# Attention values gathered with the value block stationary and the tokens streaming, in two column tiles of TensorE

## The chip, the cores and the metric

One core of one Trainium2 chip runs the whole program. The metric is the device time of one execution in microseconds (us). Five instruction streams run beside each other and meet at semaphores: TensorE (PE, matmuls), VectorE (DVE), ScalarE (ACT), GpSimd (POOL) and SyncE (SP, which starts the DMAs).

## What is computed

One layer of a small language model over a batch of 8 sequences of 512 tokens, model width 256, 16 heads of 16, hidden width 1024. The only input that differs by token is a nesting level from 0 to 31, so every token's row is one of 32 embedding rows.

```python
levels = _compute_levels(token_ids, NUM_LEVELS)      # 0..31, a clipped running sum
h = level_emb[levels] * SCALE
q, k, v = jnp.split(_layernorm(h) @ w_attn, 3, axis=-1)          # 16 heads of 16
wei = softmax(causal(einsum('bhqd,bhkd->bhqk', q, k) * hs ** -0.5))
h = h + einsum('bhqk,bhkd->bhqd', wei, v) @ w_proj
# then the quantised feed-forward part
h1 = bit_linear(_layernorm(h), w1)                   # 256 -> 1024
h1 = silu(depthwise_conv1d(h1, conv_w, conv_b))      # 3 taps along the tokens
h = h + bit_linear(h1, w2)                           # 1024 -> 256
```

## The kernel before

Attention over 512 keys collapses to attention over 32 levels. For each sequence b the kernel holds `expo[r]`, 128 partitions x 4 blocks x 512 tokens: block c holds four heads times 32 levels, and the value is exp(score - max) times how often the level has occurred so far. A row of attention output is then a product of `expo` with a small block-diagonal matrix of the 32 levels' values, divided by the head's sum.

The steps of one sequence b, by function:

- `spread_levels` (PE), `mark_levels` (DVE, L1255), `put_count` (ACT): one-hot levels and their counts. `score_rows` (PE, L361) and `find_max` (DVE, L1264), four of each: the row maxima; `negate_max`, `turn_max`, `put_max` turn them. `score_cols` (PE, L381 and L382) and `exponent` (ACT, L720): the exponentials. `weigh` (POOL): times the counts.
- `gather_values` (PE, L398), once for each of four token tiles t: four matmuls with 128 tokens of `expo` stationary and the 68 columns of `v_blk` (64 values, 4 ones for the sums) streaming. The result has tokens on the partitions.
- `normalise` (DVE, L1281 and L1284), once for each t: the reciprocal of the 16 sums of each token and a multiplication of the 256 values.
- `turn_y` (PE, L408), twice: four transposes each, and `put_yt` (ACT, L726) copies the result to `y_t`, features on the partitions.
- `project` (PE, L419 and L421), twice: w_proj on `y_t`, plus the embedding row. `put_h1` (ACT, L732) copies it to `h1`.
- `row_stats` and `variance` (DVE), `root` (POOL), `layer_norm` (ACT, L742), `find_amax` and `invert_amax` (DVE), `scale_up` and `round_up` (ACT, L748 and L755), `quantise`, `high_part`, `low_part` (POOL): the second layer norm and the rounding to 8 bits, then a transposing DMA.

The order on every engine is written out by hand. After a prologue, `attend(i, par)` is called on each engine for i = 0 to 4 and works on four sequences at once: values and projection of sequence i + 1, score columns of i + 2, score rows of i + 3, normalisation of h1 of i. What follows is called the mixed stage here (about 104 to 140 us): the last two sequences' attention is written out in between the first matmuls of the feed-forward part (`expand`, PE L518) and their convolution taps (`left_outer` and `right_outer` on DVE, L1416 and L1426; `left_tap` and `middle_tap` on ACT, L822 and L831). After that only the feed-forward part runs, in `feed`, once for each sequence. There the longest DVE instruction is `find_top` (L1436, 4.4 us).

f32 matmuls appear in the profile as two records each, f16 and bf16 matmuls and f32 transposes as one. The convolution of the last hidden block (`convolve`, L529 to L531) streams 512 f32 columns through a full 128 x 128 f32 weight.

Of the kernel before, what the change touches and what calls it, by code (L numbers as in the profile page):

```python
# [14 lines left out]
P = 128  # L15
# [84 lines left out]
def build(nc, x, level_emb, w_attn, w_proj, w1, conv_w, conv_b, w2, cf, ck, out):  # L100
    with ExitStack() as ctx:
# [50 lines left out]
        v_blk = sb("v_blk", [P, SC, QH * HD + QH], F32)  # L152
# [18 lines left out]
        rden = sb("rden", [P, TT, H], F32)  # L171
        y_norm = sb("y_norm", [P, 2, TT, D], F32)
        y_t = sb("y_t", [P, 2, 2, DC, P], F32)
# [19 lines left out]
        def pair(r, q):  # L193
# [24 lines left out]
            neg_psum neg_ready score_cols exp_ready half_weighted weighted y_psum rden_ready y_ready yt_psum yt_ready h1_psum h1_ready  # L218
# [69 lines left out]
        def _(pe):  # L288
# [96 lines left out]
            def gather_values(b, r, t):  # L385

                if t == 0:
                    if b == 0:
                        pe.wait_ge(s["half_weighted"], 1)
                    pe.wait_ge(s["weighted"], 2 * b + 1)  # L390
                    wait(pe, s["yt_ready"], 2 * b - 1)
                elif t == 1:
                    wait(pe, s["yt_ready"], 2 * b)
# [8 lines left out]
            def turn_y(b, r, u):  # L402

                pe.wait_ge(s["y_ready"], TT * b + 3 + u)
                for t in range(2):
                    for j in range(DC):
                        n = (t * DC + j) * P
                        mm = nc.tensor.transpose(bank[4 + u][:, n:n + P], y_norm[:, r, 2 * u + t, j * P:(j + 1) * P],  # L408
                                                 ident)
                mm.then_inc(s["yt_psum"], 1)  # L410

            def project(b, u):

                pe.wait_ge(s["yt_ready"], 2 * b + u + 1)
                wait(pe, s["h1_ready"], 2 * (b - 1) + u + 1)
                for t in range(2):
                    n = (2 * u + t) * P
                    o = bank[6 + u][:, t * D:(t + 1) * D]
                    nc.tensor.matmul(o, at(onehot, b, slice(n, n + P)), emb_tab[:, :], start=True, stop=False)  # L419
                    for j in range(DC):  # L420
                        mm = nc.tensor.matmul(o, y_t[:, u, t, j, :], wp[:, j, :], start=False, stop=(j == DC - 1))  # L421
                mm.then_inc(s["h1_psum"], 1)

            def attend(i, par):
# [5 lines left out]
                for half in range(2):  # L430
                    for t in (2 * half, 2 * half + 1):
                        if live[1]:
                            gather_values(i + 1, 1 - par, t)
# [6 lines left out]
                if live[1]:  # L440
                    turn_y(i + 1, 1 - par, 0)
                    turn_y(i + 1, 1 - par, 1)
# [41 lines left out]
            gather_values(0, 0, 0)  # L484
            gather_values(0, 0, 1)
            turn_max(2)
            gather_values(0, 0, 2)
            gather_values(0, 0, 3)
            turn_y(0, 0, 0)
            turn_y(0, 0, 1)  # L490
            pe.wait_ge(s["wscaled"], 1)
# [42 lines left out]
            def turn_top(b):  # L534
# [3 lines left out]
                if b == 0:  # L538
                    pe.wait_ge(s["yt_ready"], 2 * B)
# [75 lines left out]
            gather_values(B - 2, 0, 2)  # L615
            gather_values(B - 2, 0, 3)
            expand(0, 4)
            expand(0, 5)
            turn_y(B - 2, 0, 0)
            expand(0, 6)  # L620
            turn_y(B - 2, 0, 1)
            project(B - 2, 0)
            project(B - 2, 1)
            gather_values(B - 1, 1, 0)
            expand(0, 7)
            gather_values(B - 1, 1, 1)
            expand(1, 0)
            gather_values(B - 1, 1, 2)
            expand(1, 1)
            convolve(0)  # L630
            gather_values(B - 1, 1, 3)
            turn_y(B - 1, 1, 0)
            expand(1, 2)
            turn_y(B - 1, 1, 1)
            expand(1, 3)
            expand(1, 4)
            project(B - 1, 0)
# [31 lines left out]
        def _(act):  # L669
# [16 lines left out]
            nc.scalar.activation(v_blk[:, :, QH * HD:], head4.unsqueeze(1).broadcast_to([P, SC, QH]),  # L686
                                 ACT.Copy).then_inc(s["v_ready"], 1)
# [33 lines left out]

            def put_yt(b, u):

                act.wait_ge(s["yt_psum"], 2 * b + u + 1)
                wait(act, s["h1_psum"], 2 * (b - 1) + u + 1)
                nc.scalar.activation(y_t[:, u, :, :, :].rearrange("p t c k -> p (t c k)"), bank[4 + u][:, :],  # L726
                                     ACT.Copy).then_inc(s["yt_ready"], 1)
# [36 lines left out]
            def attend(i, par):  # L764
# [12 lines left out]
                for u in range(2):  # L777
                    if live[1]:
                        put_yt(i + 1, u)
# [28 lines left out]
            for u in range(2):  # L808
                put_yt(0, u)
# [30 lines left out]
            def silu(b, r, q):  # L840

                if b < 2:
                    act.wait_ge(s["y_psum"], TT * (B - 1 + b))
# [95 lines left out]
            put_yt(B - 2, 0)  # L939
            left_tap(0, 5)  # L940
            put_yt(B - 2, 1)
# [22 lines left out]
            put_yt(B - 1, 0)  # L964
# [5 lines left out]
            put_yt(B - 1, 1)  # L970
# [230 lines left out]
        def _(dve):  # L1201
# [74 lines left out]
            def normalise(b, r, t):  # L1276

                w = QH * HD + QH
                view = bank[4 + t % 2][:, 0:SC * w].rearrange("p (c w) -> p c w", w=w)
                dve.wait_ge(s["y_psum"], TT * b + t + 1)  # L1280
                V.reciprocal(rden[:, t, :].rearrange("p (c j) -> p c j", j=QH),  # L1281
                             view[:, :, QH * HD:]).then_inc(s["rden_ready"], 1)
                dve.wait_ge(s["rden_ready"], TT * b + t + 1)
                V.tensor_tensor(y_norm[:, r, t, :].rearrange("p (c j d) -> p c j d", j=QH, d=HD),  # L1284
                                view[:, :, 0:QH * HD].rearrange("p c (j d) -> p c j d", d=HD),
                                rden[:, t, :].rearrange("p (c j) -> p c j", j=QH).unsqueeze(3).broadcast_to([P, SC, QH, HD]),
                                ALU.mult).then_inc(s["y_ready"], 1)
# [54 lines left out]
            def attend(i, par):  # L1342
# [9 lines left out]
                if live[1]:  # L1352
                    normalise(i + 1, 1 - par, 0)
                    normalise(i + 1, 1 - par, 1)
                if live[3]:
                    mark_levels(i + 3)
                if live[1]:
                    normalise(i + 1, 1 - par, 2)
                    normalise(i + 1, 1 - par, 3)
# [43 lines left out]
            for t in range(TT):  # L1403
                normalise(0, 0, t)
# [108 lines left out]
            normalise(B - 2, 0, 0)  # L1513
            normalise(B - 2, 0, 1)
# [4 lines left out]
            normalise(B - 2, 0, 2)  # L1519
            right_outer(0, 2)  # L1520
            normalise(B - 2, 0, 3)
# [7 lines left out]
            normalise(B - 1, 1, 0)  # L1529
            variance(B - 2)  # L1530
            normalise(B - 1, 1, 1)
# [3 lines left out]
            normalise(B - 1, 1, 2)  # L1535
            left_outer(1, 1)
            right_outer(1, 1)
            normalise(B - 1, 1, 3)
# [68 lines left out]
```

## Time and profile before

| | |
|---|---|
| median of 3 runs | 258.87 us (258.86 to 258.98) |
| the profiled execution | 258.75 us, of which the span 257.0 us |
| PE busy | 238.7 us (93% of the span) |
| DVE busy | 219.6 us (85%) |
| ACT busy | 209.9 us (82%) |
| POOL busy | 171.6 us (67%) |
| granted TensorE clock | 1.00 of full speed throughout |
| chain that ended last | PE 55%, DVE 21%, ACT 12% of the span |

The span is the time between the first and the last instruction that the profile shows; 1.75 us lie around it. A busy share is an average over the stages. Matmuls are pipelined and their ends are modelled, so that PE's busy time overstates how full it is.

### The profile page before, as it was taken

The numbers are of one execution on the slowest core, as the hardware profiler recorded it, in microseconds if no ns is written. First come the engines' busy times: TensorE is split into PE (matmuls) and PEld (weight loads), VectorE is DVE, ScalarE is ACT, GpSimd is POOL, SyncE is SP. The second block draws the span as 40 slices with busy tenths as digits, with TensorE's granted clock in tenths as the row PEclk, the third lists the DMA queues.
The fourth block names the chain that finished last, engine by engine and source line by source line (L and its number), as shares of the span: only waits on it lengthen the run. The fifth ranks groups of instructions, "written<-read, shape, count | busy, mean of one in ns | idle before, by whom it ended". The sixth has DMA issues, their size and how long they took to land.

```text
span 257.0 us, 4255 instructions
## 1 busy us (share of the span) xinstructions
PE 238.7 (93%) x1383; PEld 151.4 (59%) x1391; DVE 219.6 (85%) x384; ACT 209.9 (82%) x362; POOL 171.6 (67%) x159
## 2 busy tenths in 40 slices
PE   7879999999999999999999787989989898998985
PEld 4633587676767676567666444554645555464863
DVE  4888889787877777575899989999999999999976
ACT  5756856777777777899999999999999999999720
POOL 3053605597988888498575977768778484886950
PEclk9999999999999999999999999999999999999999
DMA  5900000004040404001304040021200102020044
GB/s 180 380 0 3 1 0 3 1 0 84 0 82 4 83 0 82 3 1 27 57 0 82 3 83 1 0 52 33 82 1 21 65 0 82 3 82 0 18 150 163
DMA packets 22230, 12.26 MB, mean 48 GB/s; under 512 B 17232, under 2 KB 21584, under 8 KB 21952
## 3 DMA queue, kind: packets, MB, share of 16 engines
q1 hardware_dynamic: 22208, 11.99, 17.0%
q8 instruction: 11, 0.18, 0.3%
q14 instruction: 11, 0.09, 0.1%
HBM read 3.60 MB, written 4.19 MB: 30 GB/s over the span
## 4 chain that ended last, share of the span: by engine, by line
PE 55%; DVE 21%; ACT 12%; issue 8%; DMA 1%; SPq 1%; ACTq 0%; DVEq 0%; another core or an unknown queue 0%
PE bank L421 11%; PE bank L398 11%; DVE r L1436 10%; PE bank L518 9%; ACT hid L855 5%; PE bank L382 4%; ACT pre L831 4%; PE bank L361 3%; PE bank L570 3%; PE bank L408 3%; PE bank L381 3%; PE bank L541 2%; DVE pre L1416 2%; PE bank L419 2%; DVE pre L1426 1%
## 5 line engine op out<-in xcount | busy, mean ns | idle before, releaser
L518 PE MATMUL bank<-xs_t,w1t 128*128 128x512 f16 x256 | 60.9, 379 | 1.1 <-ACT hid L863 0.9
L1426 DVE SCALAR_TENSOR_TENSOR pre<-bank,cws,pre 128x511 f32<-128x511 f32 x56 | 39.9, 740 | 4.1 <-ACT pre L831 3.8
L831 ACT ACTIVATE pre<-bank,cb,cws 128x512 f32<-128x512 f32 x56 | 42.6, 794 | 0.8
L1127 POOL TENSOR_TENSOR pre<-pre,wa 128x511 f32<-128x511 f32 x24 | 30.0, 1273 | 19.5 <-DVE pre L1426 19.4
L518 PEld LDWEIGHTS bank<-xs_t,w1t 128*128 128x128 f16 x256 | 24.0, 98 | 30.2 <-issue 4.7
L1067 POOL TENSOR_TENSOR hid<-hid,count 128x1024 f32<-128x1024 f32 x15 | 35.1, 2358 | 7.8 <-ACT hid L720 7.8
L1436 DVE TENSOR_REDUCE r<-hid 128x512 f32<-128x4096 f32 x8 | 35.3, 4418 | 0.3 <-issue 0.3
L855 ACT ACTIVATE hid<-pre 128x1024 f32<-128x1024 f32 (+1 forms) x32 | 33.7, 1053 | 0.3 <-POOL pre L1127 0.3
L398 PEld LDWEIGHTS bank<-v_blk,hid 128*128 128x128 f32 x256 | 30.9, 192 | 3.7 <-issue 1.4
L421 PE MATMUL bank<-wp,y_t 128*128 128x256 f32 x128 | 32.0, 380 | 0.0
L398 PE MATMUL bank<-v_blk,hid 128*128 128x68 f32 x256 | 31.5, 274 | 0.2 <-DVE y_norm L1284 0.2
L720 ACT ACTIVATE hid<-bank 128x512 f32<-128x512 f32 x32 | 19.0, 596 | 11.6 <-PE bank L382 11.0
L421 PEld LDWEIGHTS bank<-wp,y_t 128*128 128x128 f32 x128 | 21.9, 191 | 4.6
L1088 POOL TENSOR_SCALAR xq<-xr,st 128x256 f32<-128x256 f32 x32 | 14.9, 480 | 10.8 <-ACT xr L755 10.5
L1264 DVE TENSOR_REDUCE row_max<-bank 128x16 f32<-128x512 f32 x24 | 15.7, 681 | 6.8 <-PE bank L361 6.3
L1074 POOL TENSOR_TENSOR st<-st,minus_half 128x4 f32<-128x4 f32 x8 | 8.5, 1068 | 15.2 <-DVE st L1308 15.2
L755 ACT ACTIVATE xr<-xn,round_col,st 128x256 f32<-128x256 f32 x32 | 17.7, 600 | 0.2
L742 ACT ACTIVATE xn<-h,st 128x256 f32<-128x256 f32 x32 | 17.4, 598 | 0.1
L294 PE MATMUL bank<-ones 128*128 128x256 bf16 x104 | 15.6, 292 | 1.8 <-POOL round_col L1034 1.0
L1101 POOL TENSOR_TENSOR x_half<-xq,x_half 128x1024 f16<-128x1024 f32 x8 | 17.1, 2132 | 0.2
L822 ACT ACTIVATE wa<-bank,cws 128x511 f32<-128x511 f32 x24 | 16.7, 695 | 0.1
L570 PE MATMUL bank<-w2t,y_norm 128*128 128x256 f16 x128 | 15.1, 273 | 0.0
(162 smaller groups left out, 491.0 us busy)
## 6 DMA issues: line engine op xcount, KB each, us to landing
out<-h SPq DMA_DIRECT2D x7, 512.0 KB, 2.8
hid<-in_w SPq DMA_DIRECT2D x2, 1024.0 KB, 7.5
wa<-in_w_attn SPq DMA_DIRECT2D x1, 768.0 KB, 4.4
wp<-in_w_proj SPq DMA_DIRECT2D x1, 256.0 KB, 8.7
out<-h SPq DMA_DIRECT2D x1, 256.0 KB, 2.1
out<-h SPq DMA_DIRECT2D x2, 128.0 KB, 1.9
shared<-in_emb SPq DMA_DIRECT2D x1, 128.0 KB, 2.1
r<-in_ck SPq DMA_DIRECT2D x2, 64.0 KB, 2.0
```

The costliest lines, as they stand in the source:

```text
L398: mm = nc.tensor.matmul(bank[4 + t % 2][:, c * w:(c + 1) * w], expo[r][:, c, t * P:(t + 1) * P], v_blk[:, c, :], start=True, stop=True)
L421: mm = nc.tensor.matmul(o, y_t[:, u, t, j, :], wp[:, j, :], start=False, stop=(j == DC - 1))
L518: mm = nc.tensor.matmul(bank[c % 4][:, :], w1t[:, j, c * P:(c + 1) * P], xs_t[:, b, a, :, j, :], start=(j == 0 and a == 0), stop=(j == DC ...
L570: mm = nc.tensor.matmul(o, rounded(r, c, t), w2t[:, c, :], start=(c == 0), stop=(c == HC - 1))
L720: nc.scalar.activation(expo[r][:, c, :], bank[2 + (c + 1) % 2][:, :], ACT.Exp).then_inc(s["exp_ready"], 1)
L755: nc.scalar.activation(xr[:, t, :], xn[:, t, 0:D], ACT.Identity, bias=round_col[:, :], scale=st[:, 11, t:t + 1]).then_inc(s["xr_ready"], 1)
L831: nc.scalar.activation(pre[:, c % 4, :], bank[c % 4][:, :], ACT.Identity, bias=cb[:, c:c + 1], scale=cws[:, c, 1:2]).then_inc(tap_mid[c], 1)
L855: nc.scalar.activation(pair(r, q)[:, 0:n, :], pre[:, k:k + n, :], ACT.Silu).then_inc(silu_ready[q], 1)
L1067: nc.gpsimd.tensor_tensor(e, e, count[:, r:r + 1, :].broadcast_to([P, 2, T]), ALU.mult).then_inc(s["weighted"], 1)
L1127: nc.gpsimd.tensor_tensor(pre[:, c % 4, 1:T], pre[:, c % 4, 1:T], side[SIDE.index(c)][:, 1:T], ALU.add).then_inc(side_added[c], 1)
L1426: V.scalar_tensor_tensor(pre[:, c % 4, 0:T - 1], bank[c % 4][:, 1:T], cws[:, c, 2:3], pre[:, c % 4, 0:T - 1], ALU.mult, ALU.add).then_inc( ...
L1436: V.tensor_reduce(top[:, :], v, AX_XY, ALU.max, apply_absolute_value=True).then_inc(s["top_ready"], 1)
```

## The change

`gather_values` is called once for each half j of the 16 heads instead of once for each token tile. `v_blk` (now without its four columns of ones) is the stationary operand, 128 x 64, and the 512 tokens of `expo` stream past it. Two head groups are written beside each other to the partitions 0 to 63 and 64 to 127 of a bank, which puts each matmul on one column tile of 64 (tile size 128 x 64, column position 0 or 64). The sums come from two more such matmuls with `den_blk`, in which each head's 16 columns are all ones over its 32 levels, so that every sum is there 16 times, on the partition of the value that it divides. The result already has features on the partitions: `turn_y` and `put_yt` are gone, and `normalise` writes `y_t` itself. Its two instructions are now 128 x 512 each, twice for each sequence.

```diff
@@ -382,43 +383,39 @@
-            def gather_values(b, r, t):
+            def gather_values(b, r, j):
+
+                if (b, j) == (0, 1):
+                    pe.wait_ge(s["half_weighted"], 1)
                 else:
-                    pe.wait_ge(s["y_ready"], TT * b + t - 1)
-                w = QH * HD + QH
-                for c in range(SC):
-                    mm = nc.tensor.matmul(bank[4 + t % 2][:, c * w:(c + 1) * w], expo[r][:, c, t * P:(t + 1) * P],
-                                          v_blk[:, c, :], start=True, stop=True)
+                    pe.wait_ge(s["weighted"], 2 * b + j + (b == 0))
+                wait(pe, s["y_ready"], DC * (b - 1) + j + 1)
+                if b == 0:
+                    pe.wait_ge(s["wscaled"], 1)
+                    wait(pe, s["rden_ready"], j)
+                    den = bank[7]
+                else:
+                    pe.wait_ge(s["h1_ready"], 2 * (b - 1) + j + 1)
+                    den = bank[6 + j]
+                w = QH * HD
+                for n in range(2):
+                    nc.tensor.matmul(bank[4 + j][n * w:(n + 1) * w, :], v_blk[:, 2 * j + n, :], expo[r][:, 2 * j + n, :],
+                                     start=True, stop=True)
+                for n in range(2):
+                    mm = nc.tensor.matmul(den[n * w:(n + 1) * w, :], den_blk[:, :], expo[r][:, 2 * j + n, :],
+                                          start=True, stop=True)
                 mm.then_inc(s["y_psum"], 1)
...
             def project(b, u):
 
-                pe.wait_ge(s["yt_ready"], 2 * b + u + 1)
+                pe.wait_ge(s["y_ready"], DC * b + DC)
                 wait(pe, s["h1_ready"], 2 * (b - 1) + u + 1)
...
@@ -1273,18 +1237,13 @@
-            def normalise(b, r, t):
...
-                V.reciprocal(rden[:, t, :].rearrange("p (c j) -> p c j", j=QH),
-                             view[:, :, QH * HD:]).then_inc(s["rden_ready"], 1)
...
+            def normalise(b, j):
+
+                dve.wait_ge(s["y_psum"], DC * b + j + 1)
+                V.reciprocal(rden[:, j, :], bank[7 if b == 0 else 6 + j][:, :]).then_inc(s["rden_ready"], 1)
+                dve.wait_ge(s["rden_ready"], DC * b + j + 1)
+                wait(dve, s["h1_psum"], 2 * b)
+                V.tensor_tensor(y_t[:, j, :], bank[4 + j][:, :], rden[:, j, :], ALU.mult).then_inc(s["y_ready"], 1)
```

The hand-written order moves with it. The first place is DVE in one call of `attend` (i = 1). The first rows are those of before, `normalise` for the four token tiles around `mark_levels` (the cast), then the first `find_max`:

```order
L1281 RECIPROCAL rden<-bank 128x16
L1284 TENSOR_TENSOR y_norm<-bank,rden 128x256
L1281 RECIPROCAL rden<-bank 128x16
L1284 TENSOR_TENSOR y_norm<-bank,rden 128x256
L1255 CAST onehot<-bank 128x512
L1281 RECIPROCAL rden<-bank 128x16
L1284 TENSOR_TENSOR y_norm<-bank,rden 128x256
L1281 RECIPROCAL rden<-bank 128x16
L1284 TENSOR_TENSOR y_norm<-bank,rden 128x256
L1264 TENSOR_REDUCE row_max<-bank 128x16 x2
```

The same place of the changed kernel, whose numbers of lines differ (`y_norm` is now where the reciprocals are kept):

```order
L1243 RECIPROCAL y_norm<-bank 128x512
L1246 TENSOR_TENSOR y_t<-bank,y_norm 128x512
L1219 CAST onehot<-bank 128x512
L1243 RECIPROCAL y_norm<-bank 128x512
L1246 TENSOR_TENSOR y_t<-bank,y_norm 128x512
L1228 TENSOR_REDUCE row_max<-bank 128x16 x2
```

Four narrow reciprocals became two of 512 elements, and nothing was moved around them.

The second place is PE in the mixed stage, from the second gather of sequence B - 2 on. Before (L398 is the gather, L518 `expand`, L408 `turn_y`, L419 and L421 `project`):

```order
L398 MATMUL bank<-v_blk,hid 128x68 x4
L518 MATMUL bank<-xs_t,w1t 128x512 x16
L398 MATMUL bank<-v_blk,hid 128x68 x8
L518 MATMUL bank<-xs_t,w1t 128x512 x8
L408 MATMUL bank<-cf_sb,y_norm 128x128 x4
L518 MATMUL bank<-xs_t,w1t 128x512 x4
L408 MATMUL bank<-cf_sb,y_norm 128x128 x4
L419 MATMUL bank<-emb_tab,onehot 128x256
L421 MATMUL bank<-wp,y_t 128x256 x2
```

And of the changed kernel (L402 and L405 are the gather, L506 is `expand`, L416 and L418 are `project`):

```order
L402 MATMUL bank<-hid,v_blk 64x512 x2
L405 MATMUL bank<-hid,den_blk 64x512 x2
L506 MATMUL bank<-xs_t,w1t 128x512 x16
L416 MATMUL bank<-emb_tab,onehot 128x256
L418 MATMUL bank<-wp,y_t 128x256 x2
L416 MATMUL bank<-emb_tab,onehot 128x256
L418 MATMUL bank<-wp,y_t 128x256 x2
L506 MATMUL bank<-xs_t,w1t 128x512 x8
```

`project(B - 2, 0)` now stands ahead of `expand(0, 4)` and `expand(0, 5)`; before it stood behind `expand(0, 6)`.

## Rows read from the trace of the kernel before

**Rows 1.** Windows: busy us (x count) of PE, PEld, DVE, ACT, POOL; clock

```profile
65.28:78.33 13.05, 12.87 (x80) 9.09 (x80) 10.13 (x28) 9.77 (x21) 11.01 (x13) 1.00 0.21 40
104.20:140.00 35.80, 35.50 (x199) 23.68 (x201) 27.94 (x62) 34.50 (x60) 26.36 (x28) 1.00 0.16 30
```

**Rows 2.** Timeline of PE in one attend: start us, us, what

```profile
65.43 0.38 PE L351 MATMUL bank<-counts,counts_pick 128*128 128x512 f16 x1
65.64 1.90 PE L398 MATMUL bank<-v_blk,hid 128*128 128x68 f32 x16
...
68.01 0.39 PE L381 MATMUL bank<-onehot,tab_rows 128*128 128x512 bf16 x1
68.33 0.39 PE L382 MATMUL bank<-neg_t,head_rows 32*128 32x512 bf16 x1
...
73.48 0.28 PE L419 MATMUL bank<-emb_tab,onehot 128*128 128x256 bf16 x1
...
75.44 0.38 PE L361 MATMUL bank<-tab_rows,onehot 128*128 128x512 bf16 x1
```

**Rows 3.** Timeline of DVE, the same attend

```profile
64.62 1.52 DVE L1296 BATCH_NORM_STATS2 stats<-h 128x6 f32<-128x256 f32 x4 [0.63 <-ACT h L732]
...
67.47 0.25 DVE L1281 RECIPROCAL rden<-bank 128x16 f32<-128x16 f32 x1
...
68.09 0.25 DVE L1281 RECIPROCAL rden<-bank 128x16 f32<-128x16 f32 x1
...
72.18 1.29 DVE L1264 TENSOR_REDUCE row_max<-bank 128x16 f32<-128x512 f32 x2 [0.78 <-PE bank L361]
...
74.63 0.18 DVE L1322 RECIPROCAL st<-st 128x4 f32<-128x4 f32 x1
...
77.67 1.52 DVE L1296 BATCH_NORM_STATS2 stats<-h 128x6 f32<-128x256 f32 x4 [0.63 <-ACT h L732]
```

**Rows 4.** Timeline of ACT, the same attend

```profile
77.06 0.57 ACT L732 ACTIVATE h<-bank 128x512 f32<-128x512 f32 x1
```

**Rows 5.** Groups by line, DVE: xcount, then busy us in all, mean ns

```profile
L1281 DVE RECIPROCAL rden<-bank 128x16 f32<-128x16 f32 x32 | 8.1, 252 | 5.3 <-PE bank L398 5.3
...
L1255 DVE CAST onehot<-bank 128x512 bf16<-128x512 f32 x7 | 4.8, 682 | 0.1
...
L1449 DVE RECIPROCAL ht<-ht 128x4 f32<-128x4 f32 x8 | 1.4, 178 | 0.3
...
L1388 DVE RECIPROCAL winv<-wscale 128x2 f32<-128x2 f32 x1 | 0.2, 166 | 0.0
...
L1386 DVE TENSOR_SCALAR wscale<-bank 128x2 f32<-128x2 f32 x1 | 0.1, 142 | 0.0
```

**Rows 6.** Groups by line: the gathers, and the copies of y_t

```profile
L398 PE MATMUL bank<-v_blk,hid 128*128 128x68 f32 x256 | 31.5, 274 | 0.2 <-DVE y_norm L1284 0.2
...
L726 ACT ACTIVATE y_t<-bank 128x512 f32<-128x512 f32 x16 | 9.1, 598 | 2.6 <-PE bank L408 2.6
```

**Rows 7.** Timeline of PE, two f32 matmuls of a convolution

```profile
160.80 1.02 PE L529 MATMUL bank<-k_blk,tap_diag 128*128 128x512 f32 x2
161.66 1.02 PE L530 MATMUL bank<-k_blk,tap_diag 128*128 128x511 f32 x2
```

**Rows 8.** Timeline of DVE in the prologue

```profile
30.88 0.25 DVE L1281 RECIPROCAL rden<-bank 128x16 f32<-128x16 f32 x1
```

**Rows 9.** Timeline of PE in the prologue

```profile
29.16 1.90 PE L398 MATMUL bank<-v_blk,hid 128*128 128x68 f32 x16
...
34.99 0.27 PE L419 MATMUL bank<-emb_tab,onehot 128*128 128x256 bf16 x1
```

**Rows 10.** Timeline of DVE in the mixed stage

```profile
108.86 0.26 DVE L1281 RECIPROCAL rden<-bank 128x16 f32<-128x16 f32 x1 [2.14 <-PE bank L398]
...
115.31 0.42 DVE L1284 TENSOR_TENSOR y_norm<-bank,rden 128x256 f32<-128x256 f32 x1
...
119.79 0.75 DVE L1426 SCALAR_TENSOR_TENSOR pre<-bank,cws,pre 128x511 f32<-128x511 f32 x1 [2.06 <-ACT pre L831]
```

More of the change, by code:

```diff
@@ L420, in project @@
                     for j in range(DC):
-                        mm = nc.tensor.matmul(o, y_t[:, u, t, j, :], wp[:, j, :], start=False, stop=(j == DC - 1))
+                        mm = nc.tensor.matmul(o, y_t[:, j, n:n + P], wp[:, j, :], start=False, stop=(j == DC - 1))
                 mm.then_inc(s["h1_psum"], 1)
@@ L430, in attend @@
                 for half in range(2):
-                    for t in (2 * half, 2 * half + 1):
-                        if live[1]:
-                            gather_values(i + 1, 1 - par, t)
+                    if live[1]:
+                        gather_values(i + 1, 1 - par, half)
                     for c in (2 * half, 2 * half + 1):
@@ L614, in _ @@
                 expand(0, c)
-            gather_values(B - 2, 0, 2)
-            gather_values(B - 2, 0, 3)
+            project(B - 2, 0)
             expand(0, 4)
             expand(0, 5)
-            turn_y(B - 2, 0, 0)
+            project(B - 2, 1)
             expand(0, 6)
-            turn_y(B - 2, 0, 1)
-            project(B - 2, 0)
-            project(B - 2, 1)
             gather_values(B - 1, 1, 0)
             expand(0, 7)
+            expand(1, 0)
             gather_values(B - 1, 1, 1)
-            expand(1, 0)
-            gather_values(B - 1, 1, 2)
             expand(1, 1)
             convolve(0)
-            gather_values(B - 1, 1, 3)
-            turn_y(B - 1, 1, 0)
             expand(1, 2)
-            turn_y(B - 1, 1, 1)
+            project(B - 1, 0)
             expand(1, 3)
             expand(1, 4)
-            project(B - 1, 0)
             turn_top(0)
@@ L720, in exponent @@
                 nc.scalar.activation(expo[r][:, c, :], bank[2 + (c + 1) % 2][:, :], ACT.Exp).then_inc(s["exp_ready"], 1)
[L722 to L727, printed above, removed]
             def put_h1(b, u):
@@ L808, in _ @@
             for u in range(2):
-                put_yt(0, u)
-            for u in range(2):
                 put_h1(0, u)
@@ L1352, in attend @@
                 if live[1]:
-                    normalise(i + 1, 1 - par, 0)
-                    normalise(i + 1, 1 - par, 1)
+                    normalise(i + 1, 0)
                 if live[3]:
@@ L1357, in attend @@
                 if live[1]:
-                    normalise(i + 1, 1 - par, 2)
-                    normalise(i + 1, 1 - par, 3)
+                    normalise(i + 1, 1)
                 if live[3]:
@@ L1402, in _ @@
             negate_max(2)
-            for t in range(TT):
-                normalise(0, 0, t)
+            for j in range(DC):
+                normalise(0, j)
             count_group(1)
@@ L1512, in _ @@
             variance(B - 3)
-            normalise(B - 2, 0, 0)
-            normalise(B - 2, 0, 1)
+            normalise(B - 2, 0)
             left_outer(0, 0)
@@ L1518, in _ @@
             right_outer(0, 1)
-            normalise(B - 2, 0, 2)
+            normalise(B - 2, 1)
             right_outer(0, 2)
-            normalise(B - 2, 0, 3)
             right_outer(0, 3)
@@ L1528, in _ @@
             row_stats(B - 2, 1)
-            normalise(B - 1, 1, 0)
+            normalise(B - 1, 0)
             variance(B - 2)
-            normalise(B - 1, 1, 1)
             right_outer(0, 6)
@@ L1534, in _ @@
             right_outer(1, 0)
-            normalise(B - 1, 1, 2)
+            normalise(B - 1, 1)
             left_outer(1, 1)
             right_outer(1, 1)
-            normalise(B - 1, 1, 3)
             find_top(0, 0)
```

57 lines of the change are left out of this document (10 added, 47 removed).

## The prediction

> **What bounds the kernel now.** I read the windows first. In one call of `attend` (13.05 us, the steady state of five calls) PE is busy for 12.87 us, DVE for 10.13, ACT for 9.77, POOL for 11.01; in the mixed stage PE is busy for 35.50 of 35.80 us and ACT for 34.50, DVE for 27.94 [rows 1]. PE has the largest share of the chain that ended last. So PE bounds attention, and DVE has 2.9 us of slack in an `attend` and 7.9 us in the mixed stage. Then the timelines of one `attend`: PE goes from gather to scores to projection with hardly a hole [rows 2]; DVE starts its statistics of h1 at 64.62 and again at 77.67 us, after waiting 0.63 us for ACT's copy of h1, and waits 0.78 us for score rows before `find_max` [rows 3]; that copy started at 77.06, behind the four `round_up` [rows 4]. What the reader is to see: DVE's slack is small, and `normalise` stands in the middle of its queue.
>
> **What the change does to DVE decides.** It removes four reciprocals of 16 elements and four products for each sequence; one pair took 0.62 us of the queue (67.47 to 68.09) [rows 3]. It adds two reciprocals and two products of 512 elements. A 512-element instruction that reads PSUM takes 0.68 us (the cast) [rows 5], so I take 0.68 for the product, 0.64 of it before the next can start. For the reciprocal three sizes are there: 2 elements 166 ns, 4 elements 178, 16 elements 252 [rows 5]. The slopes are 12/2 = 6.0 and 74/12 = 6.2 ns for each element, where the cast shows 1.3 ns even with its fixed part in it. The three points lie on one line, 154 + 6.15 n. For n = 512 it gives 3.30 us. Bounds: below, the cast's 0.68 us, if the extra cost of small reciprocals were a start-up; above, 252 ns x 512/16 = 8.06 us, if nothing of it were fixed. A steeper line that still fits is one with a fixed part no larger than the 142 ns of a 2-element instruction [rows 5]: (252 - 142)/14 = 7.9 ns, 4.15 us. I take 3.30, since three rows agree.
>
> The Trainium skill has a rule for this ("VectorE: DVE Perf Modes", "First, the fixed hardware budget"): reciprocal is an iterated divide with a repeat count of 8. The rows agree that it is iterated (6 ns an element against 1.3 or less). At the 0.96 GHz of that page ("Specifications") eight cycles would be 8.3 ns, an estimate of 154 + 8.3 x 512 = 4.4 us, and the sum below would be about 18 us higher by it.
>
> One new `normalise` then holds DVE for 3.30 + 0.03 (gap between the pair, 0.28 minus 0.25 in today's queue) + 0.64 = 3.97 us, two of them 7.94 against four old ones at 2.48: **+5.5 us for each sequence**, more than the 2.9 us of slack. DVE becomes the bound.
>
> **PE.** Removed for each sequence: 32 records of the old gather (31.5/8 = 3.9 us) and the transposes, and on ACT two copies, 9.1/8 = 1.1 us [rows 6]. Added: eight matmuls with 512 f32 columns. The nearest row is the convolution: such a matmul (two records) starts 0.86 us after the one before [rows 7]. Each half j has four. One after another that is 3.43 us; if both column tiles work at once all the time, 1.71. No row of before shows two column tiles at once. The records suggest a value between: a f32 matmul is two passes of 0.43 us, and if they are issued in order, only the second pass of one overlaps the first of the next: 5 x 0.43 = **2.14 us**. I take that, with 1.71 (sum below: 0.43 less in each of five `attend`, 0.9 in the prologue, 0.5 in the mixed stage, 3.5 in all) and 3.43 for the range. A change of the array's tile shape costs something too: L381 to L382 (128 to 32 rows) is 0.32 us apart, L351 to L398 0.21 [rows 2], so 0.10 us on entering. The Trainium skill says the same ("TensorEngine Tiling (Array Packing)", "Key Properties": a change of tiling mode drains the array; it also lets tiles work in parallel, by which the sum would be 3.5 us lower). ACT's copies and PE's transposes had other work behind them; with DVE as the bound, taking them away gives nothing back.
>
> **One attend, once round DVE's loop**, from the start of the statistics. The gather starts 1.02 us after it (65.64 minus 64.62) [rows 2, 3]; + 0.10 + 2.14 + 0.25 (the last record's 274 ns less its slot of 108 [rows 6], and the semaphore) = 3.51, when the first reciprocal starts, where today it starts after 2.85. Then 7.94 for both `normalise` and 0.64 for the cast between them; the second gather ends long before the second reciprocal. The score rows are ready, since only the cast holds them: the wait of 0.78 is gone. `find_max` to the end of `invert_amax` takes 2.63 (72.18 to 74.81), and from there over `scale_up`, four `round_up` and the copy of h1 to the next statistics 2.86 (to 77.67) [rows 3, 4]; `project` starts only after both `normalise` but takes 1.96 us for a half (73.48 to 75.44) [rows 2] and fits below it. Sum 3.51 + 7.94 + 0.64 + 2.63 + 2.86 = 17.58 against 13.05: +4.5, five times: **+22.7 us**. Queued behind the new reciprocals are the one-hot cast, on which PE's score rows wait, and `find_max`; PE stands idle for about 4 us before the third `score_rows` (3.97 and 0.65 for `find_max`, less 0.4 for two score rows).
>
> **Prologue.** The first reciprocal today starts at 30.88 [rows 8], the gather at 29.16 and `project` at 34.99 [rows 9]. New: 29.16 + 0.10 + 2.14 + 0.25 = 31.65; the reciprocal ends at 34.95. For b = 0 both halves' sums share bank 7, so the second gather waits for that reciprocal: its own starts at 35.0 + 2.14 + 0.25 = 37.4, and `project` at 37.4 + 3.97 + 0.1 = 41.5: **+6.5 us**.
>
> **Mixed stage.** Four new `normalise` against eight old: 15.9 - 5.0 = +10.9. DVE's idle 2.14 us before the second gather [rows 10] absorbs some 1.7. But `project(B - 2, 0)` now stands ahead of `expand(0, 4)` and `(0, 5)` and waits for both `normalise`: from the last product (115.31 + 0.42) to the next tap at 119.79 DVE idles for 4.1 us today [rows 10], and I expect 6, as half a projection (1.96) and the two `expand` come between: +2. Together **+11.2 us**. What hid DVE here, 7.9 us of slack, lies in waits for ACT's taps, which come just as much later.
>
> The feed-forward part has no changed instruction: 0. **Sum**: 258.75 + 6.5 + 22.7 + 11.2 = 299.15 us; the profiled execution is 0.12 below the median, so **299.3 us**.
>
> **Rivals.**
> - *Column tiles don't overlap* (3.43 us for a half, +1.29): prologue +2.6; in an `attend` +1.29 before the first reciprocal and, since the second gather then ends at about 9.9 us, 0.5 before the second, five times 9.0; mixed stage +2.5. About 313 us. For it: f32 passes, no row of overlap. Against: both halves of a pair touch different columns and partitions. 0.15.
> - *A steeper reciprocal* (4.15 us; 16 of them, all on the path): + 0.85 x 16 = 13.6, 313 us. It is the mechanism of the skill's rule above ("VectorE: DVE Perf Modes"). 0.10.
> - *The clock falls.* Today it is granted in full (1.00), and PE's idle time is 0.18 us of an `attend` [rows 1]. With one hole of 4 us in every `attend` it may drop to 1.2 GHz for a stretch; then two halves of `project` take 7.8 us instead of 3.9 and the copy of h1 is some 3 us late, five times: 314 us. The Trainium skill ("TensorE: Matmul & The Clock Gate", "What's actually happening") says that idle stretches bring the lower level. 0.13.
> - *A flatter reciprocal*, part of the 252 ns being the strided read of PSUM: at half the slope 1.7 us, 1.6 x 16 = 25.6 less: 274 us. 0.07.
> - *The other side, faster*: the reciprocal streams at the cast's rate, 0.68 us. Then 16 x 2.62 = 41.9 less: 257.3 us, 0.6% faster, as PE's lighter work shows. It decides when a 512-element reciprocal takes less than 3.30 - 40.4/16 = 0.78 us. Against it: twelve elements more cost 74 ns [rows 5], where that rate gives at most 16. 0.05.
>
> **How the numbers follow.** My case has 0.47, its own range 295 to 302 (full overlap to small misses). Serial tiles 0.15, steeper 0.10, clock 0.13, flatter 0.07, fast 0.05, all else 0.03. 290 to 318 leaves out the two cheap cases and the tail of the clock's. Within 0.2% is what a measurement of this kernel can't tell from no change. Faster 0.04 (most of the fast case), same 0.02, slower 0.94.
>
> **What would show it.** The mean of RECIPROCAL 128x512: 3.3 us. DVE busy in an `attend` up from 10.1 to about 15.4 of 17.6 us (10.13 less 4 x 0.67, plus 7.96), PE's idle before `score_rows` waiting for `find_max`, the start of `spread_levels` 17.6 us apart. The new f32 records: pairs 0.43 us apart, five slots for four matmuls. First `find_top` some 40 us later, and from there an unchanged distance between one and the next. Wrong if the reciprocal takes under 1 us, or if the records of the two column tiles follow each other without overlap.

## The result, and the profile after

The changed kernel takes 311.58 us (median of 4 runs, 311.39 to 312.86) against 258.87: ratio 1.2046, 95% interval 1.2014 to 1.2079. The profiled execution took 311.71 us, its span 309.8. The forecast was slower, 299.3 us, range 290 to 318. Ratios compare undisturbed executions: of experiment 3's four, two (288.88 and 289.33 us) lie more than 1.5% above the fastest and are left out. The page of after (busy time and share of the span by engine; the granted clock in tenths, in 40 slices of the span):

```profile
PE 253.9 (82%) x1199; PEld 132.0 (43%) x1199; DVE 261.9 (85%) x352; ACT 202.0 (65%) x346; POOL 171.8 (55%) x159
...
PEclk9999859899697986979958879999999999999999
```

DVE's busy time rose from 219.6 to 261.9 us, PE's from 238.7 to 253.9 although it has less to compute, and the granted clock is no longer full: the trace has nine dips between 36 and 186 us, some of them side by side in these slices. Groups by line (count, then busy us, mean ns, idle time before with its releasers) show why:

```profile
L1243 DVE RECIPROCAL y_norm<-bank 128x512 f32<-128x512 f32 x16 | 53.7, 3353 | 6.6 <-PE bank L405 6.5
L418 PE MATMUL bank<-wp,y_t 128*128 128x256 f32 x128 | 44.5, 488 | 0.0
...
L1228 DVE TENSOR_REDUCE row_max<-bank 128x16 f32<-128x512 f32 x24 | 15.6, 679 | 10.0 <-PE bank L362 10.0
...
L362 PE MATMUL bank<-tab_rows,onehot 128*128 128x512 bf16 x32 | 12.6, 434 | 22.8 <-DVE row_max L1228 19.9 <-DVE onehot L1219 2.0 <-DVE tab_rows L1336 0.6
...
L416 PE MATMUL bank<-emb_tab,onehot 128*128 128x256 bf16 x32 | 11.2, 350 | 12.2 <-DVE y_t L1246 12.2
```

The reciprocal of 512 elements is the second group of the kernel: 16 of 3353 ns, where 32 of 252 ns stood [rows 5]. The same 128 projection matmuls take 488 ns each, not the 380 ns they took before (32.0 us in all): part of them ran at a lower clock. PE waited 19.9 us for `find_max` ahead of score rows and 12.2 us for `y_t` ahead of `project`.

The same `attend` as in [rows 2], on PE:

```profile
66.68 0.38 PE L352 MATMUL bank<-counts,counts_pick 128*128 128x512 f16 x1
66.98 1.08 PE L402 MATMUL bank<-hid,v_blk 128*64 128x512 f32 x4
67.89 1.03 PE L405 MATMUL bank<-hid,den_blk 128*64 128x512 f32 x4
68.86 0.39 PE L382 MATMUL bank<-onehot,tab_rows 128*128 128x512 bf16 x1
...
70.13 1.08 PE L402 MATMUL bank<-hid,v_blk 128*64 128x512 f32 x4
...
73.71 0.60 PE L362 MATMUL bank<-tab_rows,onehot 128*128 128x512 bf16 x2 [0.36 <-DVE onehot L1219]
78.30 0.61 PE L362 MATMUL bank<-tab_rows,onehot 128*128 128x512 bf16 x1 [3.98 <-DVE row_max L1228]
...
78.91 1.91 PE L418 MATMUL bank<-wp,y_t 128*128 128x256 f32 x4
...
84.28 1.03 PE L418 MATMUL bank<-wp,y_t 128*128 128x256 f32 x4
```

And on DVE, which answers to [rows 3]:

```profile
66.61 1.39 DVE L1255 BATCH_NORM_STATS2 stats<-h 128x6 f32<-128x256 f32 x4
...
68.97 3.36 DVE L1243 RECIPROCAL y_norm<-bank 128x512 f32<-128x512 f32 x1
72.36 0.69 DVE L1246 TENSOR_TENSOR y_t<-bank,y_norm 128x512 f32<-128x512 f32 x1
...
73.57 3.35 DVE L1243 RECIPROCAL y_norm<-bank 128x512 f32<-128x512 f32 x1
76.95 0.69 DVE L1246 TENSOR_TENSOR y_t<-bank,y_norm 128x512 f32<-128x512 f32 x1
77.56 1.28 DVE L1228 TENSOR_REDUCE row_max<-bank 128x16 f32<-128x512 f32 x2
...
83.21 0.69 DVE L1228 TENSOR_REDUCE row_max<-bank 128x16 f32<-128x512 f32 x1 [2.45 <-PE bank L362]
```

Three things are to be seen. The two halves of the gather are short (the first from 66.98 to 68.86). PE then stands for 3.98 us ahead of the score rows at 78.30, because DVE is in two reciprocals and two products from 68.97 to 77.6. And the four f32 records of the projection that follow take 1.91 us, where at the end of this `attend` four take 1.03. The windows of this stretch (columns as in [rows 1]) give the clock:

```profile
core 0: us, PE busy (x) PEld busy (x) DVE busy (x) ACT busy (x) POOL busy (x), PEclk, DMA share, GB/s
...
74.00:78.30 4.30, 0.32 (x3) 0.01 (x1) 4.27 (x4) 0.00 (x0) 2.91 (x2) 0.80 0.54 104
78.30:82.30 4.00, 4.00 (x11) 2.92 (x12) 2.42 (x4) 2.05 (x5) 0.20 (x1) 0.50 0.00 0
```

0.50 of full speed is the 1.2 GHz level. It was granted after the hole and stayed through half of the projection; the copy of h1 and the last `find_max` came late (DVE idles 2.45 us at 83.21, for PE). An `attend` takes 18.2 or 19.3 us in turn instead of 13.05.

Read by the starts of `spread_levels` and of the first `find_top`, the loss lies so (us):

| stretch | before | after | forecast of the difference |
|---|---|---|---|
| third `spread_levels` to the fourth (prologue) | 13.90 | 22.73 (+8.8) | +6.5 |
| four `attend` | 52.19 | 75.28 (+23.1) | +18.1 |
| last `attend` and mixed stage, to the first `find_top` | 39.44 | 60.18 (+20.7) | +15.7 |
| first to last `find_top` | 110.63 | 110.57 (-0.1) | 0 |

The first row is not the whole prologue; what precedes it is the same within 0.13 us. The feed-forward part did not change, as forecast. The other three stretches each lose 2 to 5 us more than forecast.

### The profile page after: what moved, and what is told of

The parts are those of the page before. It is cut to its first block, busy times and chain, and to the rows that moved or that the text cites. A ratio compares the mean times of both kernels' runs of the same rounds, so it can differ in the third digit from the quotient of the medians.

```text
span 309.8 us, 3838 instructions
## 1 busy us (share of the span) xinstructions
PE 253.9 (82%) x1199; PEld 132.0 (43%) x1199; DVE 261.9 (85%) x352; ACT 202.0 (65%) x346; POOL 171.8 (55%) x159
## 4 chain that ended last, share of the span: by engine, by line
PE 37%; DVE 36%; ACT 12%; issue 10%; POOL 2%; DMA 1%; SPq 1%; ACTq 0%; DVEq 0%; POOLq 0%
DVE y_norm L1243 16%; PE bank L418 12%; DVE r L1393 7%; PE bank L506 5%; ACT hid L823 4%; ACT pre L799 4%; PE bank L402 3%; PE bank L405 3%; PE bank L362 2%; PE bank L558 2%; DVE row_max L1228 2%; PE bank L416 2%; DVE pre L1373 2%; DVE pre L1383 1%; PE bank L529 1%
## 5 line engine op out<-in xcount | busy, mean ns | idle before, releaser
L506 PE MATMUL bank<-xs_t,w1t 128*128 128x512 f16 x256 | 61.8, 384 | 1.5 <-ACT hid L831 0.9
L1243 DVE RECIPROCAL y_norm<-bank 128x512 f32<-128x512 f32 x16 | 53.7, 3353 | 6.6 <-PE bank L405 6.5
L418 PE MATMUL bank<-wp,y_t 128*128 128x256 f32 x128 | 44.5, 488 | 0.0
L506 PEld LDWEIGHTS bank<-xs_t,w1t 128*128 128x128 f16 x256 | 24.1, 99 | 36.4 <-issue 10.7
L418 PEld LDWEIGHTS bank<-wp,y_t 128*128 128x128 f32 x128 | 29.8, 258 | 9.1 <-issue 4.2
L362 PE MATMUL bank<-tab_rows,onehot 128*128 128x512 bf16 x32 | 12.6, 434 | 22.8 <-DVE row_max L1228 19.9
L705 ACT ACTIVATE h<-bank 128x512 f32<-128x512 f32 x16 | 9.5, 593 | 21.6 <-PE bank L418 21.6
L402 PE MATMUL bank<-hid,v_blk 128*64 128x512 f32 x64 | 17.8, 631 | 5.3 <-DVE y_norm L1243 3.2
L721 ACT ACTIVATE st<-st 128x4 f32<-128x4 f32 x8 | 1.7, 207 | 31.3 <-DVE st L1281 31.3
L416 PE MATMUL bank<-emb_tab,onehot 128*128 128x256 bf16 x32 | 11.2, 350 | 12.2 <-DVE y_t L1246 12.2
L405 PE MATMUL bank<-hid,den_blk 128*64 128x512 f32 x64 | 18.4, 651 | 0.0
```

The costliest lines, as they stand in the source:

```text
L402: nc.tensor.matmul(bank[4 + j][n * w:(n + 1) * w, :], v_blk[:, 2 * j + n, :], expo[r][:, 2 * j + n, :], start=True, stop=True)
L405: mm = nc.tensor.matmul(den[n * w:(n + 1) * w, :], den_blk[:, :], expo[r][:, 2 * j + n, :], start=True, stop=True)
L418: mm = nc.tensor.matmul(o, y_t[:, j, n:n + P], wp[:, j, :], start=False, stop=(j == DC - 1))
L506: mm = nc.tensor.matmul(bank[c % 4][:, :], w1t[:, j, c * P:(c + 1) * P], xs_t[:, b, a, :, j, :], start=(j == 0 and a == 0), stop=(j == DC ...
L1243: V.reciprocal(rden[:, j, :], bank[7 if b == 0 else 6 + j][:, :]).then_inc(s["rden_ready"], 1)
```

## Experiments

The theory after the result is this: the reciprocals set the length of an `attend`, and what was lost beyond the forecast is the clock, which falls in the holes they open on PE. Rivals: the shared banks and the coarser gather cost it, or the order of the hand-written stage.

The kernel before was run beside them: 259.35 us for the first four, 258.82 for the next three, 259.28 for the last two. "The stretch" below is the third row of the table.

**1. Keep PE busy in the holes** (`keep_warm` issues small bf16 matmuls into a bank nobody reads at that time):

```diff
@@ attend, PE
+                if live[2]:
+                    pe.wait_ge(s["exp_ready"], SC * (i + 2) + SC)
+                keep_warm(32, bank[3])
                 for u in range(2):
                     if live[3]:
                         score_rows(i + 3, 2 + u)
@@ prologue and mixed stage, PE
+            keep_warm(24, bank[3])
             gather_values(0, 0, 1)
+            keep_warm(36, bank[3])
...
+            pe.wait_ge(s["rden_ready"], DC * (B - 2) + 1)
+            keep_warm(48, bank[6])
             project(B - 2, 0)
```

> The changed kernel with small bf16 matmuls in the long holes of PE: 32 of them in every attend between the second and the third score_rows, 60 in the prologue around the second gather, 48 in the mixed stage ahead of project(B-2, 0). Nothing else is touched. Theory A (the reciprocal bounds the kernel through DVE, and the fall of the granted clock to 1.2 GHz, which follows the holes, is what lies above it): the clock is granted in full, spread_levels come 17.2 us apart instead of 18.2 to 19.3, and the time is 296 to 300 us instead of 311.6. Rival B (the clock does not matter since PE isn't the bound): clock up, time stays within 1% of 311.6.

Measured: 296.94 us, ratio 1.1456 (1.1433 to 1.1479), as theory A expected, with a mean granted clock of 0.988 instead of 0.921. So 14.6 us came back for work that computes nothing: the clock, not the banks. DVE in one `attend` (lines are 7 higher here), and the window of this one (columns as in [rows 1]):

```profile
63.20 1.41 DVE L1262 BATCH_NORM_STATS2 stats<-h 128x6 f32<-128x256 f32 x4 [0.39 <-ACT h L712]
...
66.05 3.35 DVE L1250 RECIPROCAL y_norm<-bank 128x512 f32<-128x512 f32 x1
69.43 0.69 DVE L1253 TENSOR_TENSOR y_t<-bank,y_norm 128x512 f32<-128x512 f32 x1
...
70.63 3.35 DVE L1250 RECIPROCAL y_norm<-bank 128x512 f32<-128x512 f32 x1
74.02 0.69 DVE L1253 TENSOR_TENSOR y_t<-bank,y_norm 128x512 f32<-128x512 f32 x1
74.62 1.28 DVE L1235 TENSOR_REDUCE row_max<-bank 128x16 f32<-128x512 f32 x2
...
80.11 1.08 DVE L1262 BATCH_NORM_STATS2 stats<-h 128x6 f32<-128x256 f32 x3 [0.97 <-ACT h L712]
```

```profile
core 0: us, PE busy (x) PEld busy (x) DVE busy (x) ACT busy (x) POOL busy (x), PEclk, DMA share, GB/s
63.50:80.40 16.90, 15.97 (x89) 8.66 (x88) 15.41 (x24) 8.56 (x18) 11.05 (x12) 1.00 0.17 32
```

At the full clock the `attend` is 16.91 us long and DVE is busy for 15.4 of them, one instruction behind the other; it waits 0.97 us for the copy of h1 and for little else. That is the forecast's own mechanism, without the clock's.

**2. Take away the reciprocal's price.** The product stays, the sums are copied instead of inverted, so the output is not divided by them.

```diff
-                V.reciprocal(rden[:, j, :], bank[7 if b == 0 else 6 + j][:, :])...
+                V.tensor_copy(rden[:, j, :], bank[7 if b == 0 else 6 + j][:, :])...
```

> The changed kernel with each 128x512 reciprocal replaced by a copy of the same shape and source (values are then multiplied by the sums, not divided). Theory A (the reciprocal's cost for each element is the whole loss): 16 x (3.35 - 0.68) = 42.7 us less DVE work, no long hole on PE, the clock back at 2.4 GHz: 255 to 265 us. Rival B (the new shape of the gather and the waits on PSUM banks cost by themselves): 275 us or more.

Measured: 267.43 us, ratio 1.0294 (1.0228 to 1.0360), between what the two theories expected. The copy takes 686 ns. 44 of the 52.7 us are gone with 16 x 2.67 = 42.7 us of DVE time. That the two numbers are close is chance: 14.6 of the 44 came back with the clock alone in experiment 1, so 29.5 (296.94 to 267.43) are left for the 42.7. An `attend` is 12.99 us, 0.06 less than before, with PE busy for 12.4 of them: the new gather is no dearer on PE than the old one with its transposes. The stretch is still 48.2 us, 8.8 more than before. DVE there, then PE:

```profile
112.95 0.75 DVE L1373 SCALAR_TENSOR_TENSOR pre<-bank,cws,pre 128x511 f32<-128x511 f32 x1 [4.92 <-ACT pre L799]
...
125.24 0.75 DVE L1383 SCALAR_TENSOR_TENSOR pre<-bank,cws,pre 128x511 f32<-128x511 f32 x1 [5.09 <-ACT pre L799]
```

```profile
117.55 0.28 PE L416 MATMUL bank<-emb_tab,onehot 128*128 128x256 bf16 x1 [2.92 <-DVE y_t L1246]
...
119.07 1.91 PE L418 MATMUL bank<-wp,y_t 128*128 128x256 f32 x4
120.77 2.31 PE L506 MATMUL bank<-xs_t,w1t 128*128 128x512 f16 x8
...
127.98 1.56 PE L402 MATMUL bank<-hid,v_blk 128*64 128x512 f32 x4 [2.08 <-ACT h L705]
```

PE waits 2.92 us for `y_t` ahead of the projection at 117.55, the four records at 119.07 then take 1.91 us, and only at 120.77 come the `expand` on which ACT's taps and, 5.09 us idle, DVE's wait. The clock fell twice in this execution, at 118.2 and at 128.4 us, behind the holes of 2.92 and 2.08 us. It did not in all four: the one with a mean clock of 0.999 took 265.06 us, the other three (0.985 to 0.993) 266.82 to 268.74.

**3. Half of the price.** Half of the tokens' sums are copied, the other half inverted; the first half is not divided.

```diff
-                V.reciprocal(rden[:, j, :], bank[...][:, :])...
+                V.tensor_copy(rden[:, j, 0:T // 2], bank[...][:, 0:T // 2])
+                V.reciprocal(rden[:, j, T // 2:T], bank[...][:, T // 2:T])...
```

> The changed kernel with each reciprocal split: the first 256 tokens are copied (not divided), the other 256 go through the reciprocal. If the cost is 154 ns + 6.2 ns for each element, the reciprocal of 256 takes 1.75 us, the pair 2.1 us instead of 3.35: 16 x 1.2 = 19 us less on DVE, and PE's holes shrink to some 2.7 us, so that the clock falls less: 280 to 288 us. If the time were a fixed cost of the wide form, the 256 elements would still take over 2.5 us and the time would stay above 300.

Measured: 284.54 and 286.74 us, ratio 1.1018 (1.0962 to 1.1073), within the expected 280 to 288. Groups by line:

```profile
L1244 DVE RECIPROCAL y_norm<-bank 128x256 f32<-128x256 f32 x16 | 27.9, 1746 | 0.0
...
L1243 DVE COPY y_norm<-bank 128x256 f32<-128x256 f32 x16 | 6.7, 417 | 4.9 <-PE bank L405 4.9
```

1746 ns for 256 elements and 3353 for 512: 6.28 ns for each further element and about 138 ns fixed. An `attend` took 14.3 to 14.6 or 16.06 us in turn. Here too PE had holes (1.9 to 2.2 us ahead of the third `score_rows`) and the mean clock was 0.976; the clock fell behind two of these five holes, and those are in the two `attend` of 16.06 us.

**4. Does the pair of column tiles need its order?**

```diff
                 for n in range(2):
                     nc.tensor.matmul(bank[4 + j][...], v_blk[:, 2 * j + n, :], expo[r][:, 2 * j + n, :],
                                      start=True, stop=True)
-                for n in range(2):
                     mm = nc.tensor.matmul(den[...], den_blk[:, :], expo[r][:, 2 * j + n, :],
```

> The changed kernel with the four matmuls of a half issued as values 0, sums 0, values 1, sums 1, so that matmuls on the same column tile follow each other and the tiles alternate only once. Theory A (overlap needs two matmuls on different column tiles next to each other): the four take about 3 us instead of 1.9, the first reciprocal of an attend starts 1.1 us later, 6 to 12 us slower than the 311.6 us. Rival B (the hardware overlaps them in any order): no change.

Measured: 312.24 us, ratio 1.2054 (1.2020 to 1.2087), the same as the changed kernel within the intervals; theory A is refuted. PE in an `attend` of this kernel, where the sums' matmul is L404:

```profile
66.82 0.38 PE L352 MATMUL bank<-counts,counts_pick 128*128 128x512 f16 x1
67.13 1.09 PE L402 MATMUL bank<-hid,v_blk 128*64 128x512 f32 x4
68.04 1.03 PE L404 MATMUL bank<-hid,den_blk 128*64 128x512 f32 x4
69.00 0.39 PE L382 MATMUL bank<-onehot,tab_rows 128*128 128x512 bf16 x1
```

Eight f32 records (four matmuls of two passes) still take four slots: 67.13 to 69.00 is 1.87 us, where the changed kernel has 1.88. In the trace the two value matmuls start 14 ns apart (7 ns in the changed kernel), and the sums 0.91 us behind the first, although the program now has the first sums matmul between the two value matmuls. So here a matmul did not wait for those issued ahead of it to the other column tile. Two tiles run side by side in either order, and the order of issue is nothing that a writer has to mind here.

**5 to 7. Where the projection stands.** One edit, in three kernels: experiment 2's, experiment 1's (there without the 48 fillers ahead of `project(B - 2, 0)`), and the changed kernel itself.

```diff
-            project(B - 2, 0)
             expand(0, 4)
             expand(0, 5)
-            project(B - 2, 1)
             expand(0, 6)
+            project(B - 2, 0)
+            project(B - 2, 1)
```

> The changed kernel with a copy in the place of each reciprocal of 512 (so the sums are not divided by; the output differs), as in the run that measured 267.43 us, and with one more edit: both projections of the sixth sequence stand behind expand(0,4), expand(0,5) and expand(0,6) again, as in the kernel before, not ahead of them. In that run 9 of the 9.2 us that were lost against the kernel before up to the first find_top lay after the attends, and in it VectorE waited 4.92 and 5.09 us for ScalarE's pre rows, which wait for these expands. Theory A (the new place of project is what costs, because its wait for y_t holds the expands back): VectorE's idle time of 5.09 us ahead of its right_outer at 125.2 goes to under 2 us, the first find_top comes 3 to 5 us earlier (135 to 137), the time is 262.5 to 264.5 us. Theory B (the tail is set by the last gather's wait for ScalarE's copy of h1, because the sums share the projection's banks, and by the order on VectorE): less than 1 us changes, 266.5 to 268.2 us.

> The changed kernel with real reciprocals, with the small filling matmuls in the attends and the prologue as in the run that measured 296.94 us, but without the 48 ahead of project(B-2,0), and with both projections of the sixth sequence behind expand(0,6). Theory A (place of project): VectorE's idle 3.41 us at 152.6 of that run goes, the first find_top comes 2 to 3.5 us earlier, 293.4 to 295 us. Theory B: VectorE's reciprocals fill the same stretch, or the matmuls at 1.2 GHz after a hole take back what is won: 296 to 298 us.

> The changed kernel with nothing but the place of project(B-2,0) and (B-2,1) put back behind expand(0,6). This is the one thing of the change that has nothing to do with the gather itself; the prediction put it at 2 us. Theory A: 308 to 310.5 us, from 311.6. Theory B: 311 to 313 us.

Measured: 261.68 us, ratio 1.0111 (1.0096 to 1.0126), from 1.0294 in experiment 2; 294.93 us, 1.1408 (1.1379 to 1.1437), from 1.1456; 308.80 us, 1.1916 (1.1871 to 1.1962), from 1.2046. The place of the projection costs 2.0 and 2.8 us with real reciprocals, as theory A expected (the first of them at the edge of the intervals, and with the 48 fillers gone too), and 5.8 us with copies, more than expected (262.5 to 264.5 us). Part of the 5.8 is the clock: experiment 2's two dips are gone in experiment 5 (clock 1.00), and against experiment 2's execution at a clock of 0.999 the gain is some 3 us. In experiment 7 a dip stays, from 158.3 to 165.1 us. DVE in experiment 5:

```profile
113.03 0.75 DVE L1373 SCALAR_TENSOR_TENSOR pre<-bank,cws,pre 128x511 f32<-128x511 f32 x1 [4.91 <-ACT pre L799]
...
121.23 0.75 DVE L1383 SCALAR_TENSOR_TENSOR pre<-bank,cws,pre 128x511 f32<-128x511 f32 x1 [1.00 <-ACT pre L799]
```

The idle 5.09 us at 125.24 of experiment 2 have become 1.00 at 121.23. The 4.91 at 113.03 remain.

**8 and 9. Where the second half of the gather stands**, in the kernels of 5 and 6.

```diff
-            gather_values(B - 2, 0, 1)
             for c in range(4):
                 expand(0, c)
+            gather_values(B - 2, 0, 1)
```

> As the run that measured 261.68 us (a copy in the place of each reciprocal, so the sums are not divided by; both projections of the sixth sequence behind expand(0,6)), with gather_values(B-2,0,1) behind expand(0,3) too, where the kernel before has the second half of its row tiles. In that run two halves of the gather (1.88 us each) stood ahead of the first expand, where the kernel before has two row tiles (1.11 us each): the expand started at 111.08, in the kernel before at 108.68, and VectorE waited 4.91 us for ScalarE's first pre row. Theory A (granularity: a half is the smallest step of the new gather, and the order was written for quarters): the expand starts near 109.2, the first find_top comes 1.5 to 2 us earlier, 259.6 to 260.3 us, so what is left of the loss without the price of the reciprocal is under 1.5 us. Theory B (what stands next on VectorE is set by its own row normalise(B-2,1) and the norm of the fifth sequence): under 0.6 us, 261.1 to 261.9 us.

> The changed kernel with real reciprocals, the small filling matmuls in attends and prologue, the projections of the sixth sequence behind expand(0,6) (the run that measured 294.93 us), and gather_values(B-2,0,1) behind expand(0,3). Theory A: 293 to 294 us. Theory B (the reciprocals bound VectorE in this stretch, whatever PE's order): 294.6 to 295.3 us. Either way it is the fastest form of the changed kernel in this study, and slower than the kernel before by 13% or more.

Measured: 262.40 us, ratio 1.0102 (1.0057 to 1.0148), no gain over 5, and outside both expectations; 293.81 us, 1.1331 (1.1285 to 1.1378), as theory A expected, 1.1 us below 6 (0.7% by the ratios, whose intervals just touch), and its stretch 2.1 us shorter (51.7 against 53.8). The trace of experiment 8 shows what stood in the way of a gain there. PE, and the windows of its first `expand`:

```profile
110.29 5.30 PE L506 MATMUL bank<-xs_t,w1t 128*128 128x512 f16 x16 [0.89 <-ACT hid L700]
115.52 1.08 PE L402 MATMUL bank<-hid,v_blk 128*64 128x512 f32 x4
```

```profile
core 0: us, PE busy (x) PEld busy (x) DVE busy (x) ACT busy (x) POOL busy (x), PEclk, DMA share, GB/s
...
110.00:112.00 2.00, 1.71 (x6) 0.72 (x7) 0.00 (x0) 1.90 (x5) 2.00 (x3) 0.75 0.03 8
112.00:114.00 2.00, 2.00 (x6) 0.74 (x5) 0.75 (x1) 1.56 (x3) 2.00 (x2) 0.50 0.00 0
114.00:116.00 2.00, 2.00 (x9) 0.65 (x9) 1.88 (x3) 1.09 (x3) 2.00 (x2) 0.90 0.00 0
```

PE reached the first `expand` before ACT had emptied its bank, stood 0.89 us, and the 16 matmuls after it took 5.30 us at a clock of 0.75 and 0.50, where experiment 5 has them in 3.63 us. That the hole brought the clock down is not shown: experiment 9 has the same hole ahead of the same `expand` (there L511), and the clock stayed full.

```profile
135.63 3.61 PE L511 MATMUL bank<-xs_t,w1t 128*128 128x512 f16 x16 [0.89 <-ACT hid L705]
```

Of the four executions of experiment 8 the one with a mean clock of 0.999 took 261.13 us, the three at 0.993 took 261.96 to 262.98, so without the dip the move may be worth some 0.5 us there. No version beat the kernel before: with the reciprocal at a copy's price and the order mended, the two best are still 1.0 and 1.1% slower. Sending the sums through ScalarE as exp(-ln) was not tried; experiments 5 and 8 are what such a kernel could hope for on VectorE's side, and ScalarE would pay for it.

## Why the prediction came out as it did

The direction and the cause were right, and the range held the time. The likeliest case, with its own range of 295 to 302, was not what happened: a rival (the clock, given 0.13) came on top of it, and smaller errors ran the other way.

- **"For n = 512 it gives 3.30 us."** Measured 3.353, and 1.746 for 256. A line through 2, 4 and 16 elements held over a factor of 32. The steeper and flatter rivals fall. The Trainium skill's repeat count of eight ("VectorE: DVE Perf Modes", "First, the fixed hardware budget") gave an estimate of 4.4 us; the measurement is 1 us below it and decides.
- **"DVE becomes the bound."** Shown by experiments 1 and 2: with the clock held it is busy for 15.4 of 16.9 us of an `attend`. Two copies in the place of two reciprocals then take 5.3 us out of its queue and 3.9 out of the `attend` (16.91 to 12.99), where PE is busy for 12.4 us and leaves little more to win. The rival that was faster does not come about even with the copy's 0.69 us (267.43): its price for the mixed stage was wrong.
- **"5 x 0.43 = 2.14 us."** The step of the overlap was too cautious. Measured 1.88 from the first gather record to the next scores, the change of tile shape on the way out included; entering took 0.30 (66.68 to 66.98) against 0.21, as forecast. The forecast named full overlap, 1.71, as its lower bound. The runs show that (four slots of 0.43 us, and the change of shape), and the rival of serial tiles falls. The reason given for five slots, that passes are issued in order, did not hold: the second tile's first pass starts 7 ns after the first tile's first one, 0.47 us before the first tile's second. The Trainium skill says that tiles work in parallel ("TensorEngine Tiling (Array Packing)", "Key Properties"), and the trace agrees.
- **"17.58 against 13.05."** At full clock it is 16.91 (experiment 1). The difference is the first term: 2.85 us from the statistics to the reciprocal (63.20 to 66.05), not 3.51. With full overlap PE is no longer later than DVE's own queue. 5 x 0.67 = 3.4 us too much.
- **The clock.** Experiment 1 prices it at 14.6 us, fillers included; the rival said 314 - 299.3 = 14.7. Its mechanism was as described: a hole of 4 us in every `attend`, `project` then at 1.2 GHz, the copy of h1 late. That the sizes agree is luck. The rival had some 3 us in each of five `attend` and nothing elsewhere. Against experiment 1 the four `attend` of the table lose 1.9 us each (75.28 against 67.85), since the fall covers about half of the projection or less, the third stretch loses 4.8 and the first 2.9; and experiment 1 itself is 1.1 us late ahead of them, with a dip of its own at 10.8 us. The forecast had the hole in its own sum ("PE stands idle for about 4 us") and gave its consequence 0.13. The Trainium skill's rule that idle stretches bring the lower level ("TensorE: Matmul & The Clock Gate", "What's actually happening") pointed the same way, and the trace agrees. Every hole of 3.98 us ahead of the third `score_rows`, five of five here and five of five in experiment 7, was followed by it. That chance should have been the largest.
- **Prologue, +6.5.** From the third to the fourth `spread_levels` experiment 6, with the clock held, adds 6.0; the changed kernel has 8.8, with the clock at 0.50 from 36 to 46 us.
- **Last `attend` and mixed stage, +15.7.** Experiment 1 adds 15.9, with the clock back but for one dip of 3.4 us: 3.9 for the `attend` and 12.1 for the mixed stage, where the forecast had 4.5 and 11.2. The "+2" for the projection's place agrees with experiments 6 and 7 (2.0 and 2.8 us). Two things were not in the sum and are small in it: the last gather waits for the copy of h1, since sums and projection now share banks (2.09 us at 168.15), and two halves are a longer block ahead of `expand` than two row tiles (experiment 9: 2.1 us).
- **"Feed-forward: 0."** Holds, 110.57 against 110.63 us.

Put together: 299.3, less 3.4 for the `attend` loops, gives 295.9; experiment 1 measured 296.94, and the clock adds 14.6. What stays open is how much of the 14.6 belongs to each single hole; the fillers were changed in one place only (experiment 6), and there together with the order.

## What to carry to other kernels

Price an instruction by its elements on the free axis: a layout that saves PE work by spreading a small result over all partitions makes VectorE redo the small work 32 times (16 elements to 512). Here the price of that reciprocal, with the clock that its holes cost and one place in the order, is all but 3 of the 52.7 us. If the sum of a forecast contains a new hole on PE, what the clock does after it belongs into the sum, not among the rivals. And if an operation's smallest step grows (quarters to halves), an order written by hand has to be written again around it.

## What the runs showed of the hardware

- Reciprocal: 166, 178, 252, 1746 and 3353 ns for 2, 4, 16, 256 and 512 elements on each partition, about 6.3 ns for each further element, where a copy has 1.05 (686 ns for 512, 417 for 256).
- Two column tiles of 128 x 64 with f32 operands work side by side: four matmuls of 512 columns in 1.88 us, whatever their order (experiment 4).
- PE at 1.2 GHz doubles the f32 projection's four records from 1.03 to 1.91 us. Fillers of 3.7 us in the hole kept the clock at 1.00 in every `attend` of experiment 1.
- Shorter holes of PE brought the lower clock only in part. It fell behind holes of 1.96 us (twice in experiment 3) and 2.92 (experiment 2), and not behind 3.00 at 35.6 us in experiment 3, 3.02 at 142.9 in experiment 9, or 2.8 at 162.8 in experiment 6. It differs between executions of one kernel too (experiment 2, mean clock 0.985 to 0.999).
